# Reordered fold, K/V and query work in an eight-core Macaron block

**Profile.** The page is one execution under the profiler, slowest core; times in us unless marked ns, Lnnn a source line. Parts: engine busy times, 40 slices in busy tenths (PEclk is TensorE's granted clock), DMA queues, the critical chain, the costliest instruction groups (busy, mean ns, idle before and its releaser), DMA issues.

```text
span 1353.6 us, 28259 instructions; the slowest of 8 cores (1336.9 to 1353.6 us)
## 1 busy us (share of the span) xinstructions
PE 1287.3 (95%) x9707; PEld 678.5 (50%) x9707; DVE 592.3 (44%) x1135; ACT 536.3 (40%) x1003; POOL 97.9 (7%) x151
## 2 busy tenths in 40 slices
PE   3999989989999998999999999999999999999999
PEld 2645535535545444444454454455555555555444
DVE  4400564644644644645534337555653241125304
ACT  4511223231232322322221201478888778885120
POOL 5000000010110100100000000212011010000000
PEclk9999999999999999999999999999999999999999
DMA  9998673996996995995986726304552112216763
GB/s 217 209 173 172 143 216 82 183 194 146 182 246 126 197 210 124 196 253 143 247 248 172 189 63 154 78 28 139 144 162 79 48 64 70 89 48 200 236 218 125
DMA packets 155655, 210.32 MB, mean 155 GB/s; under 512 B 90112, under 2 KB 100608, under 8 KB 151680
## 3 DMA queue, kind: packets, MB, share of 16 engines
q1 hardware_dynamic: 139104, 163.39, 47.5%
q0 software_dynamic: 16416, 45.13, 18.8%
HBM read 174.44 MB, written 46.14 MB: 163 GB/s over the span
## 4 chain that ended last, share of the span: by engine, by line
PE 74%; DMA 12%; SPq 5%; DVE 5%; issue 3%; ACT 1%; POOL 0%; DVEq 0%; ACTq 0%; POOLq 0%
PE ps_w L757 20%; PE ps_m L847 8%; PE ps_w L1029 6%; DMA xa<-xt 6%; PE ps_m L897 6%; PE ps_m L807 6%; PE ps_m L1089 4%; PE ps_m L987 3%; PE ps_m L1029 3%; SPq L1698 3%; PE ps_kv L1062 2%; PE ps_x L1062 2%; PE ps_kv L852 2%; PE ps_m L858 2%; DMA w1s<-w 2%
## 5 line engine op out<-in xcount | busy, mean ns | idle before, releaser
L757 PE MATMUL ps_w<-xh,w1s 128*128 128x512 bf16 x1984 | 449.4, 381 | 0.2 <-DMA w1s<-w 0.2
L757 PEld LDWEIGHTS ps_w<-xh,w1s 128*128 128x128 bf16 x1984 | 188.8, 98 | 222.1 <-issue 10.2
L1470 ACT ACTIVATE hb<-ps_w,cf_sb 128x512 bf16<-128x512 f32 x126 | 86.0, 683 | 398.9 <-PE ps_w L757 284.2
L847 PE MATMUL ps_m<-vw,xh 128*128 128x512 bf16 x512 | 142.4, 382 | 9.8 <-DVE vtok L1256 6.2
L897 PE MATMUL ps_m<-uw,sT 128*128 128x512 bf16 x588 | 144.3, 379 | 2.7 <-DVE x1buf L1207 1.3
L1029 PE MATMUL ps_w<-w1s,kt_sb 65*128 65x512 bf16 x384 | 141.8, 380 | 4.6 <-ACT vupt_sb L1541 1.5
L1207 DVE SCALAR_TENSOR_TENSOR xa<-ps_m,sg,xa 128x512 f32<-128x512 f32 x96 | 71.5, 745 | 97.7 <-PE ps_m L897 85.4
L1541 ACT ACTIVATE vupt_sb<-ps_w 128x512 bf16<-128x512 f32 x179 | 104.2, 599 | 25.2 <-PE ps_kv L1062 12.3
L852 PE MATMUL ps_kv<-wkv_sb,xh 128*128 128x128 bf16 x512 | 112.6, 220 | 0.0
L1541 ACT ACTIVATE q2l_sb<-ps_w 128x512 bf16<-128x512 f32 x179 | 103.9, 599 | 19.0 <-PE ps_kv L1062 9.2
L807 PE MATMUL ps_m<-xh,w1s 128*128 128x512 bf16 x352 | 86.1, 379 | 0.1
(11 more groups left out here) (194 smaller groups left out, 1489.3 us busy)
## 6 DMA issues: line engine op xcount, KB each, us to landing
xa<-xt SPq DMA_DIRECT2D x128, 256.0 KB, 7.3
xsb<-xt SPq DMA_DIRECT2D x50, 512.0 KB, 8.4
w1s<-w_d SPq DMA_DIRECT2D x32, 512.0 KB, 3.6
x_d<-x1buf SPq DMA_DIRECT2D x12, 1024.0 KB, 6.3
w1s<-w POOLq DMA_DIRECT2D x16, 512.0 KB, 41.2
mix<-wq POOLq DMA_DIRECT2D x32, 256.0 KB, 9.8
mix<-wop POOLq DMA_DIRECT2D x32, 256.0 KB, 9.9
w_d<-w1s SPq DMA_DIRECT2D x16, 512.0 KB, 9.9
```

Of the source, the lines that this page charges most:

```text
L757: mm = t.matmul(pw[:, :], w1s[:, 2048 * b + 128 * k:2048 * b + 128 * k + 128], xh[a % 2][:, 512 * k:512 * k + 512], start=(k == 0), stop=( ...
L847: mm = t.matmul(pv[:, :], lhs, vw[:, 512 * k:512 * k + 512], start=(k == 0), stop=(k == 15))
L1470: s.activation(hb_of(a, b)[:, :], pw[:, :], AF.Relu, bias=b1[:, b:b + 1]).then_inc(S['relu'], 1)
```

**Starting point.**

| what | before |
|---|---|
| median of 3 runs | 1360.55 us (1357.68 to 1404.57) |
| the profiled execution | 1355.1 us |
| its span, slowest core | 1353.6 us (all cores 1336.9 to 1353.6) |
| PE busy | 1287.3 us, 95% |
| DVE busy | 592.3 us, 44% |
| ACT busy | 536.3 us, 40% |
| DMA, mean over the span | 155 GB/s |

**Task.**

```python
x = x + 0.5 * ffn(layernorm(x))
x = x + attn(layernorm(x))
x = x + 0.5 * ffn(layernorm(x))

def ffn(x):            # x: 2 x 4096 x 2048
    h = relu(x @ W1.T + b1)
    alpha = softmax(h @ W2 + b2)               # 8 experts
    vx = einsum('krd,bsd->bskr', V, x)         # rank 64
    uvx = einsum('kdr,bskr->bskd', U, vx)
    return einsum('bsk,bskd->bsd', alpha, uvx)

def attn(x):           # 16 heads of 128, latent width 64
    q = einsum('bthd,hdl->bthl', heads(x @ Wq.T), q_to_latent)
    k, v = x @ Wk.T, x @ Wv.T
    logits = q . k / 8, causal; 1.5 times that where 0 <= i - j <= 64
    ctx = softmax(logits) @ (v through v_up)
    return ctx @ Wo.T
```

**Change tried.**

- The K/V products of block one for its token groups 0 and 1 leave `V` and become units of their own, `KV`, at the end of the block. `V` of these groups no longer waits for the K/V copy of block zero; group 2 does. The norm chain of block zero (`FZ`, `XH`) moves from behind the fifteenth `W1` of block one to behind its gate softmax (`ZT`).
- Folds: ten a block in blocks two to six and fourteen in block seven, instead of fourteen a block from block two on.
- W1 is stored from the blocks two to five, four slices each, instead of sixteen in block six.
- The transposes of the first tiles, the products `WU` and `T` are placed elsewhere.
- Query rows have four slots instead of two; the last two `W1` slots are reloaded later. `U` of block seven is interleaved with more of the query halves, and `A`, `QS` and `QT` of the first tiles have other places.
- `S` uses the PSUM banks w0, w1, m0 instead of w0, w1, m2; the others in that stage use m1, m2.
- At the end, `own[7]`, `U` of the eighth block and the last `W1` columns are interleaved.

```diff
+FOLD_AT = {(b, m): 10 * (b - 2) + i for b in range(2, 7)
+           for i, m in enumerate((2, 3, 5, 6, 8, 9, 11, 12, 14, 15))}
+FOLD_AT.update({(7, m): 50 + m for m in range(14)})
...
-    o += [('T', 0, 0, 0), ('SP', 0, 2, 0), ('T', 0, 1, 0), ('SP', 0, 3, 0)]
+    o += [('T', 0, 0, 0), ('SP', 0, 2, 0)]
...
-        if m == 14:
-            o += [('FZ', 0, 0, 0), ('XH', 0, 0, 0)]
...
-    o += h[:4] + e[3][2] + h[4:5] + [('KT', 0, 0, 0), ('XH', 0, 1, 0)] + h[5:]
+    o += h[:3] + [('FZ', 0, 0, 0), ('XH', 0, 0, 0)] + h[3:4] + e[3][2]
+    o += h[4:6] + [('KT', 0, 0, 0), ('XH', 0, 1, 0)] + h[6:]
+    o += [('KV', 1, 0, 0), ('KV', 1, 1, 0)]
...
+def fold_entry(b, m):
+
+    f = FOLD_AT.get((b, m))
+    if f is None:
+        return []
+    return [('FQ', f // 2, f % 2, 0) if f < 32 else
+            ('FO', (f - 32) // 4, f % 4, 0)]
...
-            f = 14 * (b - 2) + m - 2
-            if m >= 2 and f < 64:
-                o.append(('FQ', f // 2, f % 2, 0) if f < 32 else
-                         ('FO', (f - 32) // 4, f % 4, 0))
+            o += fold_entry(b, m)
...
-    o += [u7[2], u7[3], ('T', 7, 2, 0)] + u7[4:6] + [('A', 0, 0, 0)]
-    o += q[1][:4] + u7[6:8] + [('T', 7, 3, 0)] + q[1][4:]
-    o += u7[8:12] + q[2][:4] + u7[12:]
-    o += [('FZ', 7, 0, 0), ('XH', 7, 0, 0)] + q[2][4:]
+    o += u7[2:4] + [('T', 7, 2, 0)] + u7[4:5] + q[1][:4]
+    o += u7[5:8] + [('T', 7, 3, 0)] + q[1][4:] + u7[8:11] + q[2][:4]
+    o += u7[11:14] + q[2][4:6] + [('A', 0, 0, 0)] + q[2][6:] + u7[14:]
+    o += [('FZ', 7, 0, 0), ('XH', 7, 0, 0)] + q[3][:4]
...
-    o += own[7] + u8[10:] + wa + x3[7] + wb
+    o += own[7][:2] + u8[10:12] + own[7][2:3] + u8[12:13] + own[7][3:]
+    o += u8[13:] + wa[:4] + x3[7] + wa[4:] + wb
...
-                        if 0 < a < NB and b == 0:
+                        if 1 < a < NB and b == 0 or a == 1 and b == 2:
                             t.wait_ge(S['kve'], a)
-                    if a < NB:
+                    if a == 1 and b < 2:
+                        for k in range(16):
+                            mm = t.matmul(
+                                pv[:, :],
+                                xh[1][:, 512 * k + 128 * b:
+                                      512 * k + 128 * b + 128],
+                                vw[:, 512 * k:512 * k + 512],
+                                start=(k == 0), stop=(k == 15))
+                        mm.then_inc(S['v'], 1)
...
+                elif st == 'KV':
+                    for k in range(16):
+                        mm = t.matmul(ps_kv[:, 128 * b:128 * b + 128],
+                                      xh[a][:, 512 * k + 128 * b:
+                                            512 * k + 128 * b + 128],
+                                      wkv[:, 128 * k:128 * k + 128],
+                                      start=False, stop=False,
+                                      skip_group_check=True)
+                    mm.then_inc(S['kvp'], 1)
...
-                            t.wait_ge(R['x2l'][a % 2], 16 * (a // 2 + 1))
+                            t.wait_ge(R['x2l'][a % 4], 16 * (a // 4 + 1))
...
-                elif st == 'W1' and a == 6:
-                    y.wait_ge(R['w1l'][b], 16)
-                    y.dma_start(out=w1_d[b],
-                                in_=w1s[:, 2048 * b:2048 * b + 2048]
+                elif st == 'W1' and 2 <= a < 6 and b % 4 == 2:
+                    m = 4 * (a - 2) + b // 4
+                    y.wait_ge(R['w1l'][m], 16)
+                    y.dma_start(out=w1_d[m],
+                                in_=w1s[:, 2048 * m:2048 * m + 2048]
                                 ).then_inc(S['w1sv'], 16)
```

More of the change, by code:

```diff
@@ L62, in first_tiles @@
     return (b1[0:2] + r1[0:1] + b1[2:3] + rn[0:1] + xn[0:2] + b1[3:4] + r1[1:2]
-            + b1[4:5] + xp[0:1] + rn[1:2] + xn[2:4] + b1[5:6] + xp[1:2]
-            + r1[2:3] + xp[2:3] + rn[2:3] + xn[4:6] + b1[6:7] + xp[3:4]
-            + b1[7:8] + r1[3:4] + xp[4:5] + rn[3:4] + xn[6:8] + xp[5:8])
+            + xp[0:1] + rn[1:2] + xn[2:4] + b1[4:6] + r1[2:3] + xp[1:2]
+            + rn[2:3] + xn[4:6] + b1[6:8] + r1[3:4] + xp[2:3] + rn[3:4]
+            + xn[6:8] + xp[3:8])
 def first_blocks():
@@ L96, in first_blocks @@
     h = back_half(0)
-    o += h[:4] + e[0][0] + h[4:6] + e[0][1] + e[0][2] + h[6:]
-    o += wu(5, 6, 7)
+    o += h[:4] + e[0][0] + h[4:6] + e[0][1] + e[0][2] + h[6:7]
+    o += wu(5, 6, 7) + h[7:]
     at = {}
@@ L106, in first_blocks @@
              13: (10, 11, 12), 14: (13, 14, 15)}
-    o += [('T', 0, 0, 0), ('SP', 0, 2, 0), ('T', 0, 1, 0), ('SP', 0, 3, 0)]
+    o += [('T', 0, 0, 0), ('SP', 0, 2, 0)]
     for m in range(8, 16):
         o.append(('W1', 1, m, 0))
+        if m == 8:
+            o += [('T', 0, 1, 0), ('SP', 0, 3, 0)]
         if m == 12:
@@ L216 @@
 LAG = 3
-Q_AFTER = ((('QX', 2), ('QN', 3), ('QR', 5), ('QL', 8), ('QM', 11)),
-           (('QX', 1), ('QN', 2), ('QR', 3), ('QL', 5), ('QM', 8)))
-AFTER = {'FR': 3, 'FN': 5, 'XH': 5, 'X3': 6}
+Q_AFTER = (('QX', 2), ('QN', 3), ('QR', 5), ('QL', 8), ('QM', 11))
+Q1_AT = (('QX', 3), ('QN', 4), ('QR', 5), ('QL', 7), ('QM', 10))
+AFTER = {('FR', 0): 3, ('FN', 0): 5, ('XH', 0): 5, ('XH', 1): 7,
+         ('X3', 0): 6, ('X3', 1): 8}
 def first_part(tok):
@@ L265, in placed_now @@
         for tok in due:
-            if tok[0] == 'QT' and ('QM', tok[1], 0, 0) not in o:
+            if (tok[0] == 'QT' and tok[1] > 0
+                    and ('QM', tok[1], 0, 0) not in o):
                 kept.append(tok)
@@ L271, in placed_now @@
                 a = tok[1]
-                for st, wait in Q_AFTER[a == 1]:
+                for st, wait in Q_AFTER:
                     later(c + wait, (st, a, 0, 0))
         due = kept
+    if 0 in tiles:
+        for st, c in Q1_AT:
+            later(c, (st, 1, 0, 0))
     for c, n in enumerate(steps):
@@ L291, in spread @@
                 begun[tok[1]] = c
-            if tok[0] in AFTER:
-                d = begun[tok[1] % 8] + AFTER[tok[0]]
+            if (tok[0], tok[2]) in AFTER:
+                d = begun[tok[1] % 8] + AFTER[(tok[0], tok[2])]
                 if d > c:
@@ L316, in placed @@
             at.setdefault(n0 + LAG + 4, []).append(('CT', j - 1, 0, 0))
+        if j == 0:
+            at.setdefault(n0 + 2, []).append(('QT', 0, 1, 0))
         if j < 7:
-            at.setdefault(n0 + (count // 8 if j else 0), []).extend(
-                [('A', j + 1, 0, 0), ('QS', j + 1, 0, 0)])
+            if j > 0:
+                at.setdefault(n0 + count // 8, []).extend(
+                    [('A', j + 1, 0, 0), ('QS', j + 1, 0, 0)])
             for p in range(2):
@@ L330, in phase2_order @@
     o += [('T', 7, 1, 0), ('SP', 7, 3, 0)] + q[0][2:4] + u7[:2] + q[0][4:]
-    o += [u7[2], u7[3], ('T', 7, 2, 0)] + u7[4:6] + [('A', 0, 0, 0)]
-    o += q[1][:4] + u7[6:8] + [('T', 7, 3, 0)] + q[1][4:]
-    o += u7[8:12] + q[2][:4] + u7[12:]
-    o += [('FZ', 7, 0, 0), ('XH', 7, 0, 0)] + q[2][4:]
-    o += q[3][:4] + [('KT', 7, 0, 0), ('XH', 7, 1, 0)]
-    o += q[3][4:6] + [('KM0', 0, 0, 0)] + q[3][6:]
+    o += u7[2:4] + [('T', 7, 2, 0)] + u7[4:5] + q[1][:4]
+    o += u7[5:8] + [('T', 7, 3, 0)] + q[1][4:] + u7[8:11] + q[2][:4]
+    o += u7[11:14] + q[2][4:6] + [('A', 0, 0, 0)] + q[2][6:] + u7[14:]
+    o += [('FZ', 7, 0, 0), ('XH', 7, 0, 0)] + q[3][:4]
+    o += q[3][4:6] + [('KT', 7, 0, 0), ('XH', 7, 1, 0), ('KM0', 0, 0, 0)]
+    o += q[3][6:]
     o += [(st, 0, 0, 0) for st in ('QS', 'QX', 'QN', 'QR')]
     o += q[4][:2] + [('KM1', 0, 0, 0)] + q[4][2:4]
-    o += [('QL', 0, 0, 0), ('QM', 0, 0, 0)] + q[4][4:6]
-    o += [('QT', 0, 0, 0)] + q[4][6:7] + [('QT', 0, 1, 0)] + q[4][7:]
+    o += [('QL', 0, 0, 0), ('QM', 0, 0, 0), ('A', 1, 0, 0), ('QS', 1, 0, 0)]
+    o += q[4][4:7] + [('QT', 0, 0, 0)] + q[4][7:]
     at = placed()
@@ L461 @@
            'U': ('x1', N_U), 'FQ': ('fe', N_FE), 'FO': ('fe', N_FE),
-           'WM': ('wme', one(count_of('WM'))), 'Q': ('qe', N_Q),
+           'WM': ('wm', {('WM', 0, 0): 2}), 'Q': ('qe', N_Q),
            'QT': ('qte', N_QT), 'A': ('ae', N_A), 'CT': ('cte', N_CT),
@@ L470 @@
            'KT': ('kte', N_KT), 'XP': ('xh', N_XP),
-           'WU': ('wue', one(count_of('WU'))),
+           'WU': ('wm', {('WU', 0, 0): 3}),
            'S': ('ex', count_of('S'))}
@@ L486, in place_banks @@
     ring = {'W': ['w0', 'w1'], 'M': ['m0', 'm1', 'm2'], 'X': ['x'],
-            'S': ['w0', 'w1', 'm2'], 'B': ['m0', 'm1'],
+            'S': ['w0', 'w1', 'm0'], 'B': ['m1', 'm2'],
             'C': ['m0', 'm1', 'w0', 'm2', 'w1']}
@@ L514 @@
 SIGNALS = ('b1', 'r1', 'lnx', 'st', 'nb1', 'xh', 'w', 'wa', 'rla', 'wh', 'relu', 'rlh', 'z',
-           'zte', 'sm', 'ez', 'v', 'sp', 'tp', 'st_', 'u', 'kvf',
+           'zte', 'sm', 'ez', 'v', 'sp', 'tp', 'st_', 'u', 'kvf', 'kvp',
            'x1', 'b2', 'fz', 'lnf', 'r2', 'fzv', 'kve', 'kn', 'kt', 'kte',
-           'xh2', 'x2p', 'x1st', 'wm', 'wme', 'fold', 'wue',
+           'xh2', 'x2p', 'x1st', 'wm', 'fold',
```

(50 more changed lines are left out.)

**Effect.** Faster: a run takes 1.3% less time than it did.

The changed kernel takes 1342.85 us in the median of four runs, against 1359.66 us of the kernel before. Runs in which a die ran at a lower clock are left out of every ratio here, and of all medians and means from here on. Without them the medians are 1342.2 and 1358.8 us, 16.6 us apart, and the ratio is 0.9865, 95% interval 0.9839 to 0.9892, that is 15 to 22 us.

A forecast was written before the change was run, and what follows sets the result against it. TensorE, busy 95% of the span, was taken to bound the kernel, so only gaps count. Gains of 17 us less 2 for new waits take 15 from 1360.5, giving 1345.5 us, range 1334 to 1356.

The forecast's parts named there:

- The frame: Whole kernel: TensorE is busy 95% of the span and its matmul work stays, so only closing gaps before matmuls gains.
- The surest gap: Block one: V waits 6.2 us for block zero's K/V copy; other matmuls would cover about 7 us; counted 8 us.
- The clock: Behind V's wait in block one: granted clock averages 0.82 and 0.84 of full speed, losing some 2.3 us more.
- Folds: Ten a block instead of fourteen should remove most of the 5.0 us spent waiting for folded weights; counted 4 us.
- stores: Before a V waiting 3.7 us for sp, transposes wait in SyncE's queue; fewer stores there may save 1 us.
- Query stage: Of 100 us, 7.4 are idle, 2.3 for query rows; four slots and spread output units give 3 us.
- New waits: Waits the change itself would add, place not named: 2 us set against the gains.
- the first rows: Their gaps, 7.3 us beyond the first 15.4, hang on loads; the new order gives 1 us.
- The way to the other side: Later norm chain and block seven's extra folds hold sp and transposed rows 8 us in each of two blocks: 1362 us.

**Why the prediction was right, and where it was not.**

The prediction was 1345.5 us; the kernel takes 1342.85. The frame held: PE's busy time stayed at 1287 us and all the gain is gaps. The sum came out near with its largest step wrong, and that is in part luck. Forecast were 15 us; the mean of the eight cores gained 12.6 (1346.3 to 1333.7 us). The 6 us that were missing ahead of block two were partly made up by attention and the last feed-forward, 3.6 us, for which the prediction had no term, and the slowest core, which is the metric, gained 16.6 us where the mean core gained 12.6.

**The main cause of the outcome.** About half of the gain is the spacing of the transfers in phase one: with folds ten a block and the W1 stores spread over four blocks, and nothing else changed, the kernel took 1347.3 us beside 1355.4, ratio 0.9939 (0.9915 to 0.9963), of the 0.9865 of the whole change. On the mean core it is 5.6 of about 12 us. The larger part of the rest is phase two, 4.8 us of the mean core's span. It comes neither from the spacing nor from the block-one part: with the spacing alone phase two took 555.2 us, as before (555.0), and with the block-one part alone undone 550.0, as in the changed kernel (550.2). Which of the edits in phase two brings it was not run; the traces show that waits for query rows (2.3 us), for the causal mask (2.1 us) and of one `U` (1.0 us) are gone. The block-one part, the split K/V products and the later norm chain, brought nothing that can be measured: with it alone undone the mean core took 1333.2 us, and 1333.7 with it.

**"The surest gap": V of block one behind the K/V copy, counted at 8 us, the clock behind it included.** This is the step that failed. The stretch up to block two shortened by 1.9 us, not 8, and undoing the block-one part did not give even that back. The prediction asked only how many matmuls would now cover the wait (about 7 us of them, two groups of V, do run ahead) and left the time of the release where it was; it named the later norm chain only as a way to a slower kernel. But the same edit put that chain behind block one's gate, and the copy came at 206.4 us instead of 199.7 (changed kernel core 0, before core 1): the release moved by as much as the cover, and V waited 4.9 us two groups later, 4.9 to 7.3 us over the cores. With the chain put back ahead of the gate the wait for the copy was gone, and a gap of 3.1 to 6.6 us stood before the gate, since ScalarE's relu is behind the chain. What held the chain was a load of x that SyncE issued behind two transposes; with the rows that those transposes turn formed one W1 later besides, block two started at 208.9 us and the kernel took 1328.4 us, mean core 1323.5. VectorE's 3.84 us of idle time for that load stood in the trace of the kernel before, and the prediction has no step for it. Whether the split K/V products have a part in the 1328.4 us was not run.

**The clock, 2.3 of those 8 us.** The mechanism is right, and the term did not come, since the gap stayed: the granted clock was 0.74 of full speed in 200 to 210 us. Without the gap it is 1.00: in the run with those rows one W1 later PE's idle time between the first `W1` and block two fell by 5.2 us in the mean (7.1 to 1.9), and block two came 7.9 us earlier; the other 2.7 us fit the clock, counted at 2.3.

**Folds, counted at 4 us, and stores, at 1.** Right in kind and a little small in size: 5 for the two together, and alone the pair measured 5.9 us between block two and the queries on the mean core and 8 on the slowest core's time. The prediction added up the waits that name a weight load. But with fourteen folds a block most gaps bore other names (`sp`, `x1buf`, relu), and in a block with sixteen W1 stores and ten folds the transposes landed after 14.2 us instead of 9.7, so the traffic of the folds delays others too. The two edits are also no sum of two terms. With fourteen folds a block and the stores spread, the kernel took 1361.0 us; with ten folds and the stores in block six, 1344.4; the changed kernel with both edits takes 1342.2, and on the mean core these are 1346.1, 1337.9 and 1333.7. In these runs the stores could leave block six without loss only as the folds thinned out, and block six took ten folds without loss only as the stores had left.

**Query stage, counted at 3 us.** Too large: in the 100 us that the prediction read, idle time fell by 2.1 us, from 7.4 to 5.3. The 2.3 us for query rows are gone, 1.2 of new wait came (a maximum on VectorE), and up to the first attention step the stage is 1.2 us shorter. Attention and the last feed-forward, of which the prediction said nothing, gave 1.9 and 1.7 us more.

**New waits, counted at 2 us; the first rows, at 1.** The new ones in phase two are 1.2, 1.7 and 1.6 us on the slowest core, and 4.6 us more, in blocks two and three, are folds that wait for a bank held by a late `U`; the first `W1` starts 0.7 us earlier in the mean. **The way to the other side**, 16 us from the later chain and the folds of block seven, did not occur: block seven carries its fourteen folds at 96.5 us without a gap, where it took 90.3 with none, and blocks two to six are shorter by that work.

**What to carry to other kernels.**

A wait is covered only if its release stays where it is. When an edit moves both the waiter and the chain that releases it, follow the chain back to the first thing that no reordering of the waiter touches; here it was a load, three engines away. If three orders of the same chain show the same gap under three names, look behind the chain.

Traffic of several kinds that share one queue and the same DMA engines is to be budgeted for each stage, and their placements changed together: one of the two edits here, without the other, cost 4 and 12 us of mean core span against the pair.

**What the runs showed that was not expected.**

- The cost of transfers is not in proportion to their number: four folds more in each of four blocks, with four W1 stores each, cost 15.5 us between blocks two and seven (581.2 against 565.7 us, mean core), though these six blocks carry the same 64 folds in both kernels, while the DMA engines' share in the worst block went from 0.89 to 1.00. Two folds and five weight loads more beside sixteen stores cost 7.5 us in one block (101.7 against 94.2). Whether the full engines or the order in SyncE's queue sets this was not told apart; a run with the W1 stores on another queue would.
- Forming and transposing the rows of one tile one W1 later in one block, with the norm chain ahead of the gate, was worth 6.4 us on the mean core, more than the spacing of all folds and stores (5.6 us).
